# First layer: split of the expert weights at other moments, all value products through pair sums, seven buffers

**Trace summary.** The page is one execution under the profiler, slowest core; times in us unless marked ns, Lnnn a source line. Parts: engine busy times, 40 slices in busy tenths (PEclk is TensorE's granted clock), DMA queues, the critical chain, the costliest instruction groups (busy, mean ns, idle before and its releaser), DMA issues.

```text
span 2088.8 us, 31188 instructions
## 1 busy us (share of the span) xinstructions
PE 1988.0 (95%) x11616; PEld 1673.4 (80%) x11616; DVE 1435.1 (69%) x2819; ACT 781.8 (37%) x1583; POOL 584.7 (28%) x390
## 2 busy tenths in 40 slices
PE   6678889999988999999999999799999999999999
PEld 2123579999986888888888888699899999999987
DVE  6797357777765676767666676667667667667685
ACT  2141344334344444443444443333333333343333
POOL 3686221001012222322322223222312213222212
PEclk9898689999987999999999999999999999999999
DMA  4101111001011101101110101110101001010001
GB/s 139 43 0 21 37 38 33 28 17 29 3 34 36 43 26 33 49 28 34 44 36 24 41 14 36 36 36 24 36 24 36 26 26 44 16 44 26 20 7 41
DMA packets 29637, 68.36 MB, mean 33 GB/s; under 512 B 6129, under 2 KB 7281, under 8 KB 29489
## 3 DMA queue, kind: packets, MB, share of 16 engines
q1 hardware_dynamic: 28016, 63.74, 10.1%
q10 hardware_dynamic: 1472, 2.62, 0.4%
HBM read 59.99 MB, written 2.10 MB: 30 GB/s over the span
## 4 chain that ended last, share of the span: by engine, by line
PE 86%; DVE 5%; POOL 4%; issue 3%; ACT 1%; DMA 1%; SPq 0%; DVEq 0%; POOLq 0%; ACTq 0%
PE ps_y L377 7%; PE ps_y L379 7%; PE ps_y L378 7%; PE ps_q L377 7%; PE ps_q L378 7%; PE ps_q L379 7%; PE ps_s L628 6%; PE ps_kv L379 6%; PE ps_kv L378 6%; PE ps_kv L377 6%; PE ps_qT L613 3%; PE ps_acc L452 2%; PE ps_oT L377 2%; PE ps_oT L379 2%; PE ps_oT L378 2%
## 5 line engine op out<-in xcount | busy, mean ns | idle before, releaser
L1124 POOL TENSOR_TENSOR rnorm<-meansq,mhalf 128x5 f32<-128x5 f32 (+1 forms) x128 | 159.2, 1244 | 964.2 <-DVE meansq L1509 964.2
L1505 DVE TENSOR_REDUCE sumsq<-squares 128x5 f32<-128x640 f32 (+1 forms) x128 | 113.5, 887 | 289.3 <-ACT squares L923 289.3
L377 PE MATMUL ps_kv<-wqkv_hi,hT_hi 128*128 128x256 f32 (+1 forms) x1024 | 290.5, 284 | 5.7 <-DVE qk_hat L1524 5.7
L379 PE MATMUL ps_kv<-wqkv_hi,hT_lo 128*128 128x256 f32 (+1 forms) x1024 | 290.3, 283 | 0.0
L378 PE MATMUL ps_kv<-wqkv_lo,hT_hi 128*128 128x256 f32 (+1 forms) x1024 | 289.9, 283 | 0.0
L757 ACT ACTIVATE oT_hi<-ps_oT 128x512 fp32r<-128x512 f32 (+2 forms) x256 | 117.8, 460 | 442.5 <-PE ps_oT L379 441.4
L377 PE MATMUL ps_y<-wo_hi,oT_hi 128*128 128x512 f32 x608 | 253.4, 417 | 3.3 <-DVE oT_lo L1245 3.2
L377 PE MATMUL ps_q<-wqkv_hi,hT_hi 128*128 128x512 f32 (+1 forms) x640 | 247.6, 387 | 0.0
L379 PE MATMUL ps_q<-wqkv_hi,hT_lo 128*128 128x512 f32 (+1 forms) x640 | 245.9, 384 | 0.0
L378 PE MATMUL ps_q<-wqkv_lo,hT_hi 128*128 128x512 f32 (+1 forms) x640 | 245.9, 384 | 0.0
L379 PE MATMUL ps_y<-wo_hi,oT_lo 128*128 128x512 f32 x608 | 240.6, 396 | 0.0
(11 more groups left out here) (304 smaller groups left out, 4176.1 us busy)
## 6 DMA issues: line engine op xcount, KB each, us to landing
stage<-in_l_qkv SPq DMA_DIRECT2D x64, 384.0 KB, 3.0
stage<-in_l_o SPq DMA_DIRECT2D x36, 512.0 KB, 3.7
stage<-in_l_qkv SPq DMA_DIRECT2D x16, 288.0 KB, 2.8
v_by_head<-v_padded SPq DMA_DIRECT2D x32, 66.0 KB, 2.3
x<-in_x ACTq DMA_DIRECT2D x4, 512.0 KB, 8.6
ctxn<-in_ctx SPq DMA_DIRECT2D x4, 512.0 KB, 10.6
ctxT<-in_ctxT SPq DMA_DIRECT2D x1, 2048.0 KB, 8.0
out_x<-x SPq DMA_DIRECT2D x8, 256.0 KB, 2.0
```

What stands on the lines that cost most here:

```text
L377: pe.matmul(out, sh, mh, start=(k == 0), stop=False)
L379: last = pe.matmul(out, sl, mh, start=False, stop=(k == n - 1))
L1124: pool.tensor_tensor(rs[:, 0:k], ms[:, 0:k], mhalf[:, 0:k], ALU.pow).then_inc(sem("rnorm"), 1)
L1505: dve.tensor_reduce(ss[:, 0:nq], sq[:, 0:nq * d].rearrange("p (h c) -> p h c", h=nq), AX.X, ALU.add)\
```

**Timings so far.**

| What | before |
|---|---|
| profiled execution, its own time | 2090.76 us |
| its span | 2088.8 us |
| PE busy | 1988.0 us (95%) |
| DVE busy | 1435.1 us (69%) |
| ACT busy | 781.8 us (37%) |
| POOL busy | 584.7 us (28%) |
| mean granted TensorE clock | 0.965 |
| span from start to the last `o_by_head` of the first attention | 220.93 us |

**Computes.**

```python
q = _pointwise(Wq, bq, x)
k = _pointwise(Wk, bk, cond)
v = _pointwise(Wv, bv, cond)
...
dots = jnp.einsum('bhdt,bhdtw->bhtw', qh, k_win) * scale
attn = jax.nn.softmax(dots, axis=-1)
out = jnp.einsum('bhtw,bhdtw->bhdt', attn, v_win)
```

**Change tried.**

- ScalarE cuts the high parts after positions 3, 4, 9 and 10, and GpSimd the low parts after positions 4, 5, 10 and 11.
- GpSimd starts its first product only when VectorE has normalised all eight tiles (`ln_xn`).
- GpSimd subtracts the maximum from six positions and no longer from ten; VectorE takes the other four, in two instructions after its products 1 and 2.
- All pairs go through a pair sum: 15 on GpSimd, and the last on VectorE in two halves. TensorE adds the last two pair sums in halves, first banks 0 and 1, then 2 and 3.
- The ring has seven buffers; the seventh lies on the two staging slots, so VectorE waits for the last low part before its first product.
- TensorE sums six weights ahead of the first pair sum and the others between the pair sums. ScalarE copies the first pass out later in its order, and the reciprocal is taken after product 24 and no longer after 22.

```diff
-    RING = 6
+    RING = 7
-    direct = lambda p, w: w >= W0 - 2 or (p == 0 and w < 2)
...
+    LAST = 2 * W0 - 2
+    released = [("acc_mm", 2 * j + 4) if j % 2 == 0 else ("pair", j // 2 + 1) for j in range(LAST)]
...
-                for j in added:
-                    if j == W0:
-                        for w in range(W0 // 2, W0):
-                            weight_sum(w)
+                for w in range(6):
+                    weight_sum(w)
+                for j in range(0, LAST - 2, 2):
                     add_products(j)
-                    if j < W0 and added.index(j) < W0 // 2:
-                        weight_sum(added.index(j))
+                    if 6 + j // 2 < W0:
+                        weight_sum(6 + j // 2)
+                for half in range(2):
+                    for j in (LAST - 2, LAST):
+                        add_products(j, (2 * half, 2 * half + 1))
...
-                    if 4 <= w < 4 + KD:
-                        cut_experts(F0, w - 4)
+                    if w in (3, 4, 9, 10):
+                        cut_experts(F0, (3, 4, 9, 10).index(w))
...
-                    if w == 3:
+                    if w == 6:
                         for d in range(4):
                             acc_out(d)
...
+            pool.wait_ge(sem("ln_xn"), T)
             for w in range(W0):
...
-                if w >= W0 - KD - 2 and w < W0 - 2:
-                    cut_experts(F0, (w - W0 + KD + 2,))
+                if w in (4, 5, 10, 11):
+                    cut_experts(F0, ((4, 5, 10, 11).index(w),))
...
-            for w in range(6, W0):
+            for w in range(6, 12):
                 sub(dots[:, w, :], dots[:, w, :], mx0[:, :]).then_inc(sem("e_sub_pool"), 1)
...
-            for j in pair_no:
+            for j in range(0, LAST, 2):
...
+                dve.wait_ge(sem("w_lo"), F0.c0 + KD)
                 for j in range(2 * W0):
                     weighted(j)
-                    if j == W0 + 6:
+                    if j in (1, 2):
+                        less_max(10 + 2 * j)
+                    if j == W0 + 8:
                         dve.wait_ge(sem("e_sum"), W0)
                         dve.reciprocal(rec[:, :], ps["y"][:, :]).then_inc(sem("rec"), 1)
+                last, odd = prod_of[LAST % RING], prod_of[(LAST + 1) % RING]
+                dve.wait_ge(sem("pv"), 2 * W0)
+                for k in range(2):
+                    dd = slice(2 * k, 2 * k + 2)
+                    dve.tensor_tensor(last[:, dd, :], last[:, dd, :], odd[:, dd, :], ALU.add).then_inc(sem("last_pair"), 1)
```

More of the change, by code:

```diff
@@ L125, in build @@
         for s in range(2):
+            if s == 0:
+                stage_at = o
             stage[s], o = at(f"stage{s}", [P, STG], F32, o)
@@ L226, in build @@
         assert o <= nc.sbuf_usable_end
-        prod_at = (work, work + slot_bytes, work + 2 * slot_bytes, ht_rest, v0_at, v0_at + slot_bytes)
+        prod_at = (work, work + slot_bytes, work + 2 * slot_bytes, ht_rest, v0_at, v0_at + slot_bytes, stage_at)
         prod_of = [at(f"pv_prod{s}", [P, 4, D], F32, prod_at[s])[0] for s in range(RING)]
@@ L440, in windowed_attention, with add_products @@
                 pe.wait_ge(sem("dots_ev"), W0 + 2)
-                def add_products(j):
+                def add_products(j, banks=range(4)):
                     p, w = steps0[j]
-                    if direct(p, w):
-                        pe.wait_ge(sem("pv"), j + 1)
-                    else:
-                        pe.wait_ge(sem("pair"), pair_no[j] + 1)
-                    for d in range(4):
+                    if j < LAST:
+                        pe.wait_ge(sem("pair"), j // 2 + 1)
+                    else:
+                        pe.wait_ge(sem("last_pair"), banks[0] // 2 + 1)
+                    for d in banks:
                         if j == W0:
@@ L452, in add_products @@
                         pe.matmul(ps_acc[:, d, :], ident[:, :], prod_of[j % RING][:, d, :], start=(w == 0),
-                                  stop=(w == W0 - 1), skip_group_check=True).then_inc(sem("acc_mm"), 1)
+                                  stop=(w == W0 - 2), skip_group_check=True).then_inc(sem("acc_mm"), 1)
                 def weight_sum(w):
@@ L813, in first_weights @@
                 def first_weights(w):
-                    if w < 6:
-                        act.wait_ge(sem("e_sub"), w // 2 + 1)
+                    if 6 <= w < 12:
+                        act.wait_ge(sem("e_sub_pool"), w - 5)
                     else:
-                        act.wait_ge(sem("e_sub_pool"), w - 5)
+                        act.wait_ge(sem("e_sub"), (w if w < 6 else w - 6) // 2 + 1)
                     if w >= 3:
@@ L828, in acc_out @@
                 def acc_out(d):
-                    act.wait_ge(sem("acc_mm"), 4 * (added.index(W0) - 1) + d + 1)
+                    act.wait_ge(sem("acc_mm"), 2 * W0 - 4 + d + 1)
                     copy(o_bh[:, d, :], ps_acc[:, d, :]).then_inc(sem("acc_ev"), 1)
@@ L1179, in pair_sum @@
                 pool.wait_ge(sem("pv"), j + 2)
-                even, odd = prod_of[j % RING], prod_of[j % RING + 1]
+                even, odd = prod_of[j % RING], prod_of[(j + 1) % RING]
                 pool.tensor_tensor(even[:, :, :], even[:, :, :], odd[:, :, :], ALU.add).then_inc(sem("pair"), 1)
@@ L1322, in windowed_attention, with less_max @@
                 dve.wait_ge(sem("max_l0"), W0 + 1)
-                for w in range(0, 6, 2):
+                def less_max(w):
                     sub(dots[:, w:w + 2, :], dots[:, w:w + 2, :],
                         mx0[:, :].unsqueeze(1).to_broadcast([P, 2, D])).then_inc(sem("e_sub"), 1)
+                for w in range(0, 6, 2):
+                    less_max(w)
                 def weighted(j):
@@ L1336, in over_sum @@
                 def over_sum(k):
-                    dve.wait_ge(sem("acc_mm"), 4 * (len(added) - 1) + 2 * k + 2)
+                    dve.wait_ge(sem("acc_mm"), 2 * LAST - 4 + 4 * (k + 1))
                     dve.tensor_tensor(o_bh[:, 4 + 2 * k:6 + 2 * k, :], ps_acc[:, 2 * k:2 * k + 2, :],
```

**Estimate beforehand.** The prediction took TensorE to bound the whole kernel, but the first 221 us to be a relay in which every engine waits; 5 + 15.6 + 11 = 31.6 us saved gave about 2059 us, between 2053 and 2068 us.

**Effect.** New time over old: 0.9841, so faster.

| | before | after |
|---|---|---|
| median | 2089.4 us (2087.32 to 2091.82, 4 runs) | 2057.4 us (2051.61 to 2058.61, 4 runs) |
| ratio, 95% interval | | 0.9841 [0.9819, 0.9863] |
| span of the profiled execution | 2088.8 us | 2056.2 us |
| end of the last division of the first attention (`o_by_head`) | 220.93 us | 188.22 us |
| from there to the end | 1867.9 us | 1868.0 us |

The change saves 32 us. The span is 32.6 us shorter and the last division ends 32.7 us earlier, so all of it was gained where the change acts, and nothing was given back behind it. Three marks found in every trace cut the stretch into pieces that can be compared: the start of ScalarE's first copy of a query projection, the start of VectorE's first running maximum, and that of its last.

The account below looks back on a forecast made before the run.

Parts of the forecast that it names:

- the waits in the score loop: Score loop: VectorE's idle times of 6.81 and 8.76 us go because low parts are cut early; 15.6 us.
- The start: Before the first scores: with GpSimd held back, VectorE keeps its 0.9 us rhythm and TensorE stays busy; 5 us.
- The products: From scores done to the last division: GpSimd sets the pace, 97 us where it took 108; gain 11 us.
- the 2 us for the reciprocal: Products: GpSimd's waiting for the reciprocal, put at 2 us within the 88 us.
- the stall of the new ring: Products: VectorE stalled at each last step, with contending sums losing 20 us; with stalled score loop about 2095 us; slower 0.02.
- The terms up to the last pair sum: Products: second pair sum held until 23 us, 13 more (59), two divisions (4.7), 2 us reciprocal wait: 88 us.
- TensorE behind the last pair sum and the divisions: End of the products: 8 half-adds in part, 6 us, and two divisions, 2.5 us.

**Why the prediction was right, and where its terms were off.**

The forecast was 2059 us, 31.6 us less than before; measured were 2057.4 us, 32.0 less. It had three terms, and each is compared with its piece of the trace.

**The main cause: the waits in the score loop.** The forecast said that ScalarE's cut of chunks 2 and 3 of the expert weights stood behind a load, the load behind GpSimd's late cut of the low part, and VectorE's running maximum behind ScalarE; 15.6 us would go. Measured: from the first to the last running maximum the kernel takes 50.74 us where it took 66.49, 15.75 less and about half of the whole gain. With only the moments of the cuts moved, the kernel took 2070.35 us against 2090.53, and this piece 50.73 us. ScalarE had stood idle for 23.2 us until two loads of the staging buffer landed; with the cuts moved it waited for none. The mechanism and the size held.

**The start, undersized: 5 us said, 6.85 measured.** The mechanism held: GpSimd's products stretched two of VectorE's last three normalisations from 0.55 us to 3.53 and 3.13, and TensorE, which stood idle meanwhile for 2.72 and 1.93 us, was then granted 1.2 GHz (0.50) and took 3.79 us for its last two projections. With only GpSimd's first product held back the kernel took 2083.08 us, and the piece to the first maximum fell from 19.07 to 12.22 us. The term counted the normalisations and too little of the projections: counted from the first copy, the last normalisation ended 4.6 us earlier, near the 5 us of the forecast, and the other 2.2 us came from the projections, three of which now take 2.71 us at 2.4 GHz (granted 1.00). The Trainium skill, "SBUF — State Buffer", section "Who interferes with whom", says that a VectorE instruction in a two-port mode and one on GpSimd exclude each other for a whole instruction, and names `tensor_scalar`, the operation of the normalisation, among those that can enter such a mode. The trace agrees: a normalisation that began 0.17 us behind a GpSimd product of 3.42 us took 3.53 us and ended just behind it. VectorE's own products, which take one input from PSUM, were not stretched: three tiles took 1.82 us with GpSimd idle and 1.81 us beside one of its products.

**The products, oversized: 11 us said, 9.15 measured.** From the end of the last maximum to the last division 97 us were forecast, and 99.2 came. The mechanism held in the main: GpSimd set the pace, at 4.51 us for a pair sum, and waited the 2 us for the reciprocal that were said, and VectorE had no wait for a buffer, so that the stall of the new ring, which the forecast named as one way to end slower, did not come. The gain has two parts. TensorE's last stretch began 85.29 us behind the start of the last maximum where it had begun 91.03 us behind it, 5.74 us less, and it took 13.35 us for 12 matmuls where it had taken 16.76 for 16, 3.41 us less. Three things made the piece longer than forecast, and a fourth might have:
- Six subtractions of the maximum on GpSimd were put at 9.2 us, six tenths of the 15.33 us for ten, and took 10.4. The ten were not alike: the first three, beside VectorE's own subtractions, took 2.24 to 2.30 us each, and the others 1.26 to 1.27. The first pair sum then took 5.5 us instead of 4.55 beside VectorE's added subtractions, the second of which took 3.34 us instead of 1.6 and ended 1 us behind it. So the second pair sum ended at 23.9 us and not at 23.
- The terms up to the last pair sum (23, 59, 4.7 and 2) add up to 88.7 and were put down as 88.
- TensorE behind the last pair sum and the divisions were put at 8.5 us, and 9.2 came from the end of that sum to the end of the last division. TensorE's last stretch of 24 records runs without a break from the end of the pair sum before it, and its first six records ran at half clock, 0.85 us from one to the next instead of 0.43: about 2.5 us, an estimate.
- GpSimd's last two pair sums took 9.96 us beside the pair sum that VectorE makes in two halves, and 8.98 with that one left out. In this execution it cost the end nothing: the last sum ended at 178.99 us, and TensorE came to it at 179.92. In the kernel with the old cuts and the old start of GpSimd, where TensorE's clock rose sooner (a mean of 0.72 in the first 6 us of the stretch instead of 0.53), TensorE was through before that sum and did wait for it.

Stretches of the full change show TensorE's clock (start and end, length, busy us of TensorE, its weight loads, VectorE, ScalarE and GpSimd with their instructions, granted clock, share of DMA, GB/s):

```profile
160.00:165.00 5.00, 2.18 (x5) 0.68 (x4) 5.00 (x3) 1.71 (x3) 5.00 (x2) 1.00 0.00 0
165.00:170.00 5.00, 4.88 (x8) 1.73 (x6) 5.00 (x3) 0.60 (x1) 5.00 (x3) 0.66 0.26 42
170.00:175.00 5.00, 1.39 (x2) 0.84 (x3) 4.96 (x4) 0.00 (x0) 5.00 (x2) 0.74 0.64 104
175.00:180.00 5.00, 5.00 (x8) 1.96 (x7) 5.00 (x1) 0.00 (x0) 3.99 (x1) 0.58 0.41 67
180.00:185.00 5.00, 5.00 (x13) 2.20 (x12) 1.30 (x2) 0.00 (x0) 0.00 (x0) 1.00 0.00 0
```

TensorE, waiting for GpSimd, was busy for 2.18 us of the first stretch at 2.4 GHz. In the next three it was granted a mean between 0.58 and 0.74, so 1.2 GHz for much of the time, and 8 records fall in a full stretch at 0.58 and 13 in one at 1.00.

What brought TensorE's last stretch 5.74 us forward was narrowed down, not isolated. It was not the order by itself: with the weight sums spread and the copy-out moved, and nothing else, VectorE's waits only moved (12.0 to 11.6 us) and the piece gained 0.8 us. It was not the seventh buffer: with all of the change but six buffers the piece took 100.47 us instead of 99.90. What is left is that TensorE has 16 products and pair sums to add where it had 19, together with GpSimd starting its sums earlier. One of the three adds was put back, at the end (the last two products added one by one), and the piece took 2.1 us longer; that shows what an add costs there, and nothing of VectorE's waits. Fewer adds by themselves and shared subtractions by themselves were not tried, so this cause is argued and not shown.

The remaining 0.96 us lie ahead of all that was changed. The first load landed at the same time in both (7.26 and 7.28 us), but TensorE's second and third projections took 1.71 and 1.49 us before, 1.36 and 0.86 us after. Two variants of the full change that do the same up to there, with six buffers and with the last two products added one by one, came to the first copy at 25.98 and 26.16 us and not at 25.36, so this is chance. The two misses, 1.85 us too little at the start and 1.85 us too much in the products, cancel. That is luck, and so the total came out closer than its terms.

**What to carry to other kernels.**

A staging buffer that one engine fills from and another must release binds the two programs together: look for the engine whose late step holds the next load, and move that step, not the reader. When a wait is for a full ring, first count what the consumer must do in all: here another order by itself only moved the wait, and a seventh buffer was worth 0.6 us. When a time is scaled down from a row of like instructions, look whether they were alike. When parts of a change are tried one by one, compare the pieces of the trace they touch, since a median can carry several microseconds that belong to none of them.

**What the runs showed of the hardware.**

**The same instructions behind the change took up to 4 us less where the clock was granted sooner.** From the last division to the end the kernels took 1867.9 (before), 1868.0 (full change), 1863.8 (the product part alone, that is with the old cuts and the old start of GpSimd) and 1864.8 us (only the order of the weight sums and of the copy-out changed). The 15 us that begin 60 us behind the last division, before, in the full change, in the product part alone and in the order alone:

```profile
280.93:295.93 15.00, 13.21 (x73) 12.10 (x72) 6.12 (x12) 7.90 (x13) 2.56 (x4) 0.73 0.12 39
```

```profile
248.22:263.22 15.00, 13.20 (x73) 12.10 (x72) 6.27 (x12) 8.02 (x14) 2.70 (x4) 0.73 0.14 40
```

```profile
270.17:285.17 15.00, 13.31 (x96) 12.62 (x95) 5.83 (x11) 7.23 (x13) 1.66 (x3) 0.94 0.09 22
```

```profile
277.70:292.70 15.00, 13.17 (x93) 12.08 (x92) 6.23 (x13) 8.21 (x14) 2.58 (x4) 0.90 0.13 39
```

The granted clock is 0.73 in the first two and 0.94 and 0.90 in the others, and the latter have 93 to 96 matmul records where the former have 73. TensorE was busy for 13.2 us of each: at 0.94 instead of 0.73 that is 2.8 us more of full-speed work, an estimate. It happens without any change of the program too: four executions of the full change had spans of 2049.8 to 2056.8 us, the shortest at a mean granted clock of 0.977 and the others at 0.970 to 0.972. What decides it was not found.

**The first load took 5.62 to 7.47 us, though no change touches it.** The chain begins with it (start us, length us): before, and with the cuts alone:

```profile
1.63 7.26 DMA ctxn<-in_ctx
```

```profile
1.62 5.62 DMA ctxn<-in_ctx
```

Each kernel has one trace, so whether the load differs between executions of one kernel or from kernel to kernel is not shown.

**Two float32 inputs in SBUF on VectorE meet GpSimd's sums head-on.** The answer on the products of the full change, 170 to 182 us (duration in ns, least, median, most):

```profile
L1175 POOL TENSOR_TENSOR pv_prod<-pv_prod,pv_prod x2: 4528/5004/5479, 169.0 to 173.5; 128x2048 f32<-128x2048 f32 x2
L1361 DVE TENSOR_TENSOR pv_prod<-pv_prod,pv_prod x2: 1603/3559/5515, 173.0 to 174.6; 128x1024 f32<-128x1024 f32 x2
```

The first half sum began just ahead of the end of GpSimd's first sum and took 1.6 us, and GpSimd's second sum then took 5.48 us, 0.95 more than the first; the second half sum waited for all of it and took 5.52 us. So each stood until the other was through. The same page of the Trainium skill, "SBUF — State Buffer", section "Who interferes with whom", states this for VectorE instructions with two SBUF inputs against a GpSimd instruction that reads SBUF: they contend, by turns and not by sharing, and "Issue order, not op shape, decides who blocks." The trace agrees, with those numbers.
